# Layer 0 of a two-layer graph network: four graphs ahead of the attention heads in place of two

**Profile.** The page is one execution under the profiler, slowest core; times in us unless marked ns, Lnnn a source line. Parts: engine busy times, 40 slices in busy tenths (PEclk is TensorE's granted clock), DMA queues, the critical chain, the costliest instruction groups (busy, mean ns, idle before and its releaser), DMA issues.

```text
span 700.4 us, 22085 instructions
## 1 busy us (share of the span) xinstructions
PE 667.0 (95%) x5940; PEld 612.0 (87%) x5940; DVE 603.6 (86%) x2160; ACT 564.4 (81%) x1677; POOL 404.5 (58%) x778
## 2 busy tenths in 40 slices
PE   7679999999999999999999999999999999999973
PEld 7579999999999999999999999999999999999862
DVE  2478999999999999999999999999999999999861
ACT  2438888888888888889888888888888888888881
POOL 1134666655666566557666665666666556665442
PEclk9789999999999999999999999999999999999997
DMA  7165666677666667766666677666667766664550
GB/s 225 46 151 131 165 166 163 176 195 170 160 158 166 162 165 188 195 150 160 165 162 165 172 195 171 159 161 163 164 162 188 191 154 162 163 164 122 139 122 30
DMA packets 88149, 111.44 MB, mean 159 GB/s; under 512 B 12352, under 2 KB 55360, under 8 KB 88128
## 3 DMA queue, kind: packets, MB, share of 16 engines
q1 hardware_dynamic: 87312, 110.67, 61.7%
q10 hardware_dynamic: 816, 0.53, 0.2%
HBM read 35.66 MB, written 8.39 MB: 63 GB/s over the span
## 4 chain that ended last, share of the span: by engine, by line
PE 88%; SPq 3%; DVE 3%; issue 2%; ACT 1%; POOL 1%; DMA 1%; POOLq 0%; DVEq 0%; ACTq 0%
PE work L514 51%; PE pT_ps L523 16%; PE score_ps L607 9%; PE oT_ps L590 9%; PE work L523 2%; PE work L666 2%; SPq L359 1%; DVE masked L882 1%; DMA bk_col<-in_L_gnn_bk 1%; SPq L352 0%; ACT probs L746 0%; POOL rstd L423 0%; SPq L346 0%; DMA stacks<-parts 0%; DVE wo_lo L846 0%
## 5 line engine op out<-in xcount | busy, mean ns | idle before, releaser
L746 ACT ACTIVATE probs<-masked,neg_max 128x256 f32<-128x256 f32 x512 | 256.1, 504 | 48.0 <-POOL neg_max L443 45.5
L882 DVE CUSTOM_DVE_ANT_0 masked<-score_ps,adj_heads 128x256 f32<-128x256 f32 x512 | 192.9, 414 | 4.1 <-PE score_ps L607 1.5
L443 POOL TENSOR_SCALAR neg_max<-row_max 128x2 f32<-128x2 f32 x256 | 62.5, 248 | 164.7 <-DVE row_max L882 159.3
L523 PE MATMUL pT_ps<-ident,probs 128*128 128x128 f32 x1024 | 154.8, 274 | 1.1 <-ACT probs L746 0.9
L523 PEld LDWEIGHTS pT_ps<-ident,probs 128*128 128x128 f32 x1024 | 116.8, 140 | 15.0 <-ACT probs L746 11.8
L753 ACT COPY pT<-pT_ps 128x512 f32<-128x512 f32 x192 | 111.3, 581 | 20.1 <-PE pT_ps L523 19.9
L607 PE MATMUL score_ps<-stacks 128*128 128x256 f32 x512 | 113.5, 303 | 3.2 <-DMA stacks<-parts 2.9
L746 ACT ACTIVATION_READ_ACCUMULATOR probs<-masked,neg_max 128x1 f32 x512 | 97.6, 191 | 0.0
L607 PEld LDWEIGHTS score_ps<-stacks 128*128 128x128 f32 x512 | 77.7, 190 | 16.8 <-issue 12.3
L590 PE MATMUL oT_ps<-pT,v 128*32 128x256 f32 x1024 | 68.5, 385 | 1.3 <-ACT pT L753 1.3
L455 POOL TENSOR_TENSOR p0T_lo<-p0m,p0T_hi 128x512 fp32r<-128x512 f32 x32 | 41.3, 1292 | 35.0 <-ACT p0T_hi L813 35.0
(11 more groups left out here) (119 smaller groups left out, 2176.5 us busy)
## 6 DMA issues: line engine op xcount, KB each, us to landing
stacks<-parts SPq DMA_DIRECT2D x512, 128.0 KB, 2.5
xT<-in_xT SPq DMA_DIRECT2D x32, 256.0 KB, 3.6
adj_front<-in_adjT SPq DMA_DIRECT2D x32, 256.0 KB, 3.8
x<-in_x SPq DMA_DIRECT2D x32, 256.0 KB, 4.1
adj_heads<-in_adj SPq DMA_DIRECT2D x32, 256.0 KB, 4.1
out_x<-out SPq DMA_DIRECT2D x32, 256.0 KB, 2.6
wq_sb<-in_L_gnn_Wq_w SPq DMA_DIRECT2D x1, 256.0 KB, 3.5
wk_sb<-in_L_gnn_Wk_w ACTq DMA_DIRECT2D x1, 256.0 KB, 4.1
```

The costliest lines, as they stand in the source:

```text
L443: nc.gpsimd.tensor_scalar(neg_max[:, h, :], row_max[:, h, :], -SCALE, 0.0, ALU.mult, ALU.add).then_inc(neg_max_done, 1)
L523: mm = nc.tensor.transpose(dst[:, a, c * P:(c + 1) * P], src[:, c, a * P:(a + 1) * P], ident[:])
L746: nc.scalar.activation(probs[h % RING][:, c, :], masked[h % RING][:, c, :], ACT.Exp, bias=neg_max[:, h, c:c + 1], scale=SCALE, accum_out=r ...
L882: nc.vector.tensor_tensor_reduce(masked[h % RING][:, c, :], score_ps[h % 2][:, c, :], adj_heads[g.parity][:, c, :], 1.0, LOWEST, ALU.mult, ...
```

**Timings so far.**

| | us |
|---|---|
| median of 3 runs (lowest, highest) | 701.61 (701.48, 703.46) |
| the profiled execution: time, span | 702.35, 700.4 |
| PE / PEld busy | 667.0 (95%) / 612.0 (87%) |
| DVE busy | 603.6 (86%) |
| ACT busy | 564.4 (81%) |
| POOL busy | 404.5 (58%) |
| chain that ended last, PE's share | 88% |

**Task.**

```python
# layer 0: one head, weights masked by adj, no scale
query, key, value = x @ Wq.T + bq, x @ Wk.T + bk, x @ Wv.T + bv
weight = adj * exp(query @ key.T)
x = layernorm(x + (weight / weight.sum(-1)) @ value)
# layer 1: eight heads of 32, scores multiplied by 2*adj
q, k, v = (heads(x @ W.T + b) for W, b in ...)
attn = softmax((q @ k.T) * 32**-0.5 * (adj + adj))
x = layernorm(x + (attn @ v) @ Wo.T + bo)
```

**Patch.** Layer 0 runs for graph t+4 (`AHEAD = 4`) in place of t+2, so that its stats0, rstd0 and norm0 now belong to graph t+3 (`previous`), and `x1` has four buffers. The loop's body holds four steps in place of two, 6 times in place of 14. The fill is one list for each engine in which each stage names its graph, in place of whole steps; while filling, v0, a0 and the first graph's x1T, q and k use other PSUM banks. Biases of single columns come laid out by the host in one tensor: one DMA in place of twelve. The low parts of wq1, wk1, wv1 and wo1 are made by POOL. For the last graph, the low part of oT and the last normalisation are made by DVE, the store goes in two halves, and PE runs transposes without use ahead of y.

```diff
+UNROLL = 4
+AHEAD = 4
 TENSOR_ORDER = """
 scores:0 transpose:0 v1 w
 scores:1 transpose:1
 scores:2 x1T transpose:2 attend_last
-scores:3 q r
-scores:4 s0
-scores:5 transpose:3 k
-scores:6 transpose:4 v0 transpose:5 y
+scores:3 q
+scores:4 r transpose:3
+scores:5 s0 k transpose:4 transpose:5 v0
+scores:6 y
 scores:7 attend_first transpose:6 a0 transpose:7
 """
 VECTOR_ORDER = """
-mask:0 copy:0 stats0 v1 norm0 rsum
-mask:1 w x1T copy:1
-mask:2 copy:2
-mask:3 rows oT
-mask:4 copy:3 q
-mask:5 copy:4 p0m k copy:5
-mask:6 h1 v0 copy:6 stats1
-mask:7 copy:7 h0
+copy:0
+mask:0 stats0 v1
+mask:1 w rsum x1T
+mask:2
+mask:3 copy:1 rows copy:2 oT
+mask:4 norm0 q
+mask:5 copy:3 copy:4 p0m k copy:5
+mask:6 copy:6 copy:7 h1 v0 stats1
+mask:7 h0
 """
-TENSOR_FILL = {
-    -3: "setup:m0 setup:w_bias",
-    -2: "setup:keys w s0 v0 a0",
-    -1: "w setup:out_bias x1T q s0 k v0 a0",
-}
+TENSOR_FILL = """
+setup:m0 setup:w_bias w:0 setup:keys s0:0 v0:0 w:1 warm a0:0 s0:1 v0:1 w:2 x1T:0 s0:2 v0:2 a0:1 w:3 k:0 q:0 s0:3 a0:2
+v0:3 setup:out_bias a0:3
+"""
-    -2: "setup:wv0 w setup:wq1 p0 setup:wk1 p0T v0 xT",
+xT:0 xT:1 setup:m0 w:0 setup:wv0 p0:0 p0T:0 v0:0 w:1 xT:2 p0:1 xT:3 w:2 setup:wq1 v0:1 p0T:1 setup:wk1 x1T:0 v0:2 p0:2
...
-        FIRST_LOOPED, PAIRS = 1, (B - 4) // 2
+        FIRST_LOOPED, LOOPS = 3, (B - AHEAD - 3) // UNROLL
...
-                    for tile, b in ((bq1_col, bq1), (bk1_col, bk1)):
-                        for r in range(PER_GROUP):
-                            sp.dma_start(tile[HD * r:HD * r + HD, :], b.rearrange("(r g d) -> r d g", g=GROUPS, d=HD)[r]).then_inc(layer1_landed, 16)
...
+                    if final(tail):
+                        keep_warm(pT_ps[0], 2 * WARM)
...
+                    if final(tail):
+                        for gr in range(GROUPS):
+                            nc.vector.tensor_tensor(oT_sb[:, gr, :], oT_ps[:, gr, :], r_sb[:, gr, :], ALU.mult).then_inc(oT_done, 1)
+                        for gr in range(GROUPS):
+                            dve.wait_ge(oT_hi_done, tail.count(1, gr + 1))
+                            lo = lo_part(oT_lo[:, gr, :], oT_sb[:, gr, :], oT_hi[:, gr, :])
+                        lo.then_inc(oT_lo_done, 1)
```

More of the change, by code:

```diff
@@ L65 @@
 copy:0
-exp:0 w copy:1 x1T copy:2
+exp:0 w copy:1 x1T
 exp:1
-exp:2 q r
-exp:3 p0 oT copy:3 k p0T
-exp:4 copy:4 v0 xT copy:5
+exp:2 q r copy:2
+exp:3 oT copy:3 p0 k copy:4 p0T
+exp:4 v0 copy:5 xT
 exp:5
@@ L98 @@
 SPLIT = tuple(name for name in SETUP if name not in BY_TENSOR[1:])
+LO_BY_POOL = ("wq1", "wk1", "wv1", "wo1")
+LO_BY_DVE = tuple(name for name in SETUP if name not in LO_BY_POOL)
 WARM_UP = 24
-TENSOR_FILL = {
-    -3: "setup:m0 setup:w_bias",
-    -2: "setup:keys w s0 v0 a0",
-    -1: "w setup:out_bias x1T q s0 k v0 a0",
-}
-SCALAR_FILL = {
-    -3: "xT setup:m0",
-    -2: "setup:wv0 w setup:wq1 p0 setup:wk1 p0T v0 xT",
[L108 to L119, removed]
+WARM = 6
+AHEAD = 4
+STAGE_GRAPH = {"xT": AHEAD + 1, "xT_lo": AHEAD + 1, "load": AHEAD + 1, "load_x": AHEAD + 1,
+               **dict.fromkeys(("w", "s0", "v0", "a0", "p0", "p0T", "rows", "p0m", "h0", "x_plus", "p0T_lo"), AHEAD),
+               **dict.fromkeys(("stats0", "rstd0", "norm0"), AHEAD - 1),
+               **dict.fromkeys(("x1T", "q", "k", "load_adj", "stack"), 1)}
+TENSOR_FILL = """
+setup:m0 setup:w_bias w:0 setup:keys s0:0 v0:0 w:1 warm a0:0 s0:1 v0:1 w:2 x1T:0 s0:2 v0:2 a0:1 w:3 k:0 q:0 s0:3 a0:2
+v0:3 setup:out_bias a0:3
+"""
+SCALAR_FILL = """
+xT:0 xT:1 setup:m0 w:0 setup:wv0 p0:0 p0T:0 v0:0 w:1 xT:2 p0:1 xT:3 w:2 setup:wq1 v0:1 p0T:1 setup:wk1 x1T:0 v0:2 p0:2
+setup:wv1 k:0 w:3 p0T:2 setup:wo1 q:0 p0:3 p0T:3 xT:4 v0:3
+"""
+VECTOR_FILL = """
+setup:m0 setup:w_bias w:0 setup:keys rows:0 setup:wv0 p0m:0 v0:0 w:1 rows:1 h0:0 stats0:0 rows:2 p0m:1 norm0:0 w:2 v0:1
+x1T:0 h0:1 stats0:1 p0m:2 v0:2 k:0 w:3 rows:3 norm0:1 q:0 p0m:3 h0:2 stats0:2 v0:3 setup:out_bias norm0:2 h0:3
+"""
+GPSIMD_FILL = """
+x_plus:0 xT_lo:0 xT_lo:1 p0T_lo:0 xT_lo:2 x_plus:1 rstd0:0 xT_lo:3 p0T_lo:1 setup:wq1 setup:wk1 x_plus:2 setup:wv1
+rstd0:1 p0T_lo:2 setup:wo1 p0T_lo:3 x_plus:3 rstd0:2 xT_lo:4
+"""
+SYNC_FILL = """
+load:0 load_x:0 load_x:1 load:1 layer1 load_adj:0 load_x:2 load:2 load:3 load_x:3 load:4 load_x:4 stack:0
+"""
 TRANSPOSED = ("L0_gnn_Wv_w", "L1_gnn_Wq", "L1_gnn_Wk", "L1_gnn_Wv", "L1_gnn_Wo")
@@ L158, in started, with build @@
         return not self.peeled or self.offset >= 0
-def build(nc, x, adj, xT, adjT, wq0, bq0, wk0, bk0, wv0, bv0, wq1, bq1, wk1, bk1, wv1, bv1, wo1, bo1, out):
+def build(nc, x, adj, xT, adjT, bias_columns, wq0, wk0, wv0, bv0, wq1, wk1, wv1, wo1, bo1, out):
     ctx = ExitStack()
@@ L175, in build @@
         ident = sb("ident", [P])
-        bq0_col, bk0_col, bq1_col, bk1_col, bv1_col = (sb(n, [C]) for n in ("bq0_col", "bk0_col", "bq1_col", "bk1_col", "bv1_col"))
+        columns = sb("columns", [5, C])
+        bq0_col, bk0_col, bq1_col, bk1_col, bv1_col = (columns[:, i] for i in range(5))
         bv0_row, bo1_row = sb("bv0_row", [D]), sb("bo1_row", [D])
@@ L199, in build @@
         h0 = sb("h0", [C, D])
-        x1 = [sb(f"x1_{i}", [C, D]) for i in range(2)]
+        x1 = [sb(f"x1_{i}", [C, D]) for i in range(UNROLL)]
         x1T_hi, x1T_lo = sb("x1T_hi", [C, N], F32R), sb("x1T_lo", [C, N], F32R)
@@ L238, in build, with filling @@
         work = [bank(f"work{i}") for i in range(3)]
[L241 to L244, removed]
+        def filling(g):
+            return g.peeled and g.offset < AHEAD
+        v1_ps, r_ps, w_ps, s0_ps, y_ps = work[0], work[0], work[1], work[2], work[2]
+        v0_ps = lambda g: work[0] if filling(g) else work[1]
+        a0_ps = lambda g: [bank[:].rearrange("p a b -> p (a b)") for bank in (pT_ps if filling(g) else (work[2], work[1]))]
+        first = lambda g: g.peeled and g.offset == 0
+        final = lambda g: g.peeled and g.offset == B - 1
+        x1T_ps = lambda g: oT_ps if first(g) else work[2]
+        q_ps = lambda g: score_ps[0] if first(g) else work[1]
+        k_ps = lambda g: score_ps[1] if first(g) else work[0]
         x_landed, xT_landed, adjf_landed, adjh_landed = (
@@ L291, in build, with fill @@
         block = ctx.enter_context(nc.Block())
-        setup_ps = {"m0": work[0], "w_bias": pT_ps[0], "keys": pT_ps[1], "out_bias": score_ps[0]}
+        setup_ps = {"m0": work[0], "w_bias": pT_ps[0], "keys": pT_ps[1], "out_bias": oT_ps}
         setup_src = {n: setup_ps["m0"] if n == "m0" else natural[n] for n in SPLIT}
-        def order_of(t, steady, fill={}):
-            return (fill.get(t.offset, steady) if t.peeled else steady).split()
+        def fill(setup, step, order):
+            for item in order.split():
+                name, _, n = item.partition(":")
+                if name in ("setup", "warm"):
+                    setup(n or name)
+                else:
+                    step(Graph(0, int(n) - STAGE_GRAPH[name]), [name])
         def wait_setup(eng, g, name):
             if g.peeled and g.offset == 0:
-                eng.wait_ge(setup_copied, SETUP.index(name) + 1)
-        FIRST_LOOPED, PAIRS = 1, (B - 4) // 2
+                if name in LO_BY_POOL:
+                    eng.wait_ge(layer1_lo_done, LO_BY_POOL.index(name) + 1)
+                else:
+                    eng.wait_ge(setup_copied, LO_BY_DVE.index(name) + 1)
+        FIRST_LOOPED, LOOPS = 3, (B - AHEAD - 3) // UNROLL
         def pipeline(eng, step):
-            for t in range(-3, FIRST_LOOPED):
+            for t in range(FIRST_LOOPED):
                 step(Graph(0, t))
-            with eng.Fori(0, PAIRS) as loop:
-                for u in range(2):
+            with eng.Fori(0, LOOPS) as loop:
+                for u in range(UNROLL):
                     step(Graph(loop, FIRST_LOOPED + u))
-            for t in range(FIRST_LOOPED + 2 * PAIRS, B + 1):
+            for t in range(FIRST_LOOPED + UNROLL * LOOPS, B + 1):
                 step(Graph(0, t))
@@ L360, in stack, with step, load, load_nodes @@
                                      f32(parts[HD * r:HD * r + HD, q_part:k_part + 1:k_part - q_part, :, :])).then_inc(stacked[g.parity][r], 16)
[L362 to L372, removed]
+            def step(t, order=("load", "load_x", "load_adj", "stack", "store")):
+                coming, mid, tail = t + (AHEAD + 1), t + 1, t + (-1)
+                def load():
+                    before = coming + (-2)
+                    if before.started:
+                        sp.wait_ge(xT_hi_done, before.count())
+                        sp.nop(nofuse=True)
+                        sp.wait_ge(xT_lo_done, before.count())
                     sp.nop(nofuse=True)
-                    load_xT(nxt)
-                    if (nxt + (-2)).started:
-                        sp.wait_ge(p0m_done, (nxt + (-2)).count())
+                    load_xT(coming)
+                    if before.started:
+                        sp.wait_ge(p0m_done, before.count())
                     sp.nop(nofuse=True)
[L378 to L381, removed]
```

(146 more changed lines are left out.)

151 lines of the change are left out of this document (87 added, 64 removed).

**After the run.** Slower: a run takes 6.3% more time than it did.

The changed kernel takes 747.25 us (median of 4 runs, 746.21 to 750.06), the kernel before 702.18; the ratio is 1.0635 (95% interval 1.0611 to 1.0659). The profiled spans are 745.3 and 700.4 us. The page of the changed kernel: busy time by engine, the instruction queues, and the chain that ended last.

The account below looks back on a forecast made before the run. TensorE was taken to bound the steady steps. First mask at 44, 28 steps 562, four without layer 0 60 and 3.5 put the last attend at 670; 12 behind it, less 1, plus 1, gave 682 us, range 674 to 692.

Parts of the forecast that it names:

- The steady step stays at 20.1 us: Steady loop steps: TensorE busy throughout and no matmul removed, so a step stays at 20.1 us; 28 full steps give 562.
- 626 us from the first mask to the last attend: Middle stretch: 28 full steps 562 us, four steps without layer 0 60, then 3.5 to the last attend.
- First mask at 44: Fill: first mask estimated at 44 us, before 46.06, with layer 0 of two more graphs in TensorE's idle and slow time.
- layer 0 start sooner: Fill: the chain loses the wait for a small bias DMA, landed at 17.55 us, that held layer 0's exponential.
- 15 us for a step without layer 0: Last four steps: 14.4 us of TensorE each, taken as 15 with some waiting; four of them 60.
- 12 us behind the last attend: End: 16.1 us falls to 12; y from 2.92 to near 1.5, VectorE in place of GpSimd saving some 2.
- From span to time: End of the sum: 1 us added to go from the profiled span to the measured time.
- The way to the other side: Steady steps: new order makes TensorE wait, 1.0 us in 28 steps costs 28, time 710 us; chance of slower 0.05.

**Why the prediction was wrong.**

The prediction was 682 us with a range of 674 to 692; the kernel took 747.25, 45 us more than before. The loss has two causes, neither of them in the idea of working further ahead; but that idea did not win anything either. The loop's body of four steps makes each return to its top cost 4 to 5.5 us: with the loop written out the changed kernel took 726.13. And norm0, layer 0's normalisation on VectorE, was put beside a long operation of GpSimd: with norm0 two heads earlier the kernel took 720.65. With both causes removed it took 701.87 against 702.78 before.

**"The steady step stays at 20.1 us."** This is the step that failed most. It rested on TensorE being busy all the time and on the change adding no matmul. Its 20.08 us was the shorter of two kinds of step, 20.07 and 20.30 in turn. And that TensorE is busy all the time is a statement about the old order: a full engine stays full only while the others deliver in time. The changed step took 20.65 us and every fourth one 24.5 to 26.2. The prediction set 626 us from the first mask to the last attend; it took 674.3 (before 638.3).

The long steps: the change of the loop's body from two steps to four was in the diff, and the sum had no term for it. In the kernel before, with only the body made four steps long, six returns took 34.8 us more and the kernel 736.11, while TensorE's first scores waited 18.8 us on nothing that an engine or a transfer had to finish. With no loop at all those waits were gone, although instructions still came in all along (49 packets on queue q8, against 64 with the loop). In the kernel before, with its body of two steps, no instruction packet moved between 110 and 640 us. The Trainium skill ("Runtime: NRT & Kernel Launch", section "Instruction fetch mechanics") says that instructions are prefetched in sequence only, in blocks of 16 KiB, and that a taken branch whose target is not held any more has to fetch it before execution goes on. The traces agree in the main: 1.05 MB in the 64 packets of q8 is 16.4 kB each (those of q14, 0.60 MB in 73, are half as large), and the cost comes at the return only. What each engine holds, no run here shows. TensorE is the engine that comes last at a return: from 100 to 640 us its matmuls and weight loads alone have waits on nothing that the profile shows, and VectorE stands waiting for its scores. These first waits are 15.5 of the 23.3 us. Some of the rest is clock: in three of the five long steps TensorE's granted clock fell from 1.00 to 0.50 (2.4 to 1.2 GHz) for 3.4 us after it had stood still, and those took 25.07 to 26.23 us, the other two 24.50 and 24.61.

The 0.5 us of the ordinary step: norm0 was moved on VectorE to a place where GpSimd computes oT_lo. There it took 888 ns a tile on average against 410 before; q's low part came late, and layer 0's value product v0 waited for it 25 times, 11.8 us. When GpSimd computed only two columns of oT_lo, norm0 took 461 ns at the same place and the step 19.97 us. The Trainium skill ("SBUF — State Buffer", section "Terms") says that VectorE and GpSimd arbitrate for one pair of ports, held for a whole instruction, and that the loser blocks. By that rule, the trace agrees: of norm0's two tiles the one begun ahead of an oT_lo of 1.40 us took 0.41, and the one begun while oT_lo ran took 1.39 and ended 0.15 us behind it; with oT_lo out of the way the two take 0.73 together.

**"First mask at 44."** It came at 59.17, before at 45.98. The prediction counted TensorE's idle time in the fill as room for two more graphs. The busy times do not tell which engine set the limit, as VectorE's rose by 13.4 us and TensorE's by 12.6. The windows of the changed kernel and then of the kernel before, each up to its first mask (PE, PEld, DVE, ACT, POOL):

```profile
0.00:59.17 59.17, 44.52 (x292) 42.33 (x292) 32.26 (x83) 20.82 (x47) 27.05 (x41) 0.89 0.45 129
```

```profile
0.00:45.98 45.98, 31.94 (x183) 29.78 (x184) 18.84 (x54) 14.35 (x33) 11.15 (x21) 0.83 0.45 129
```

The chain that ended last speaks for VectorE: up to the first mask it carries 22.9 us of that chain, before 6.9, and TensorE 15.5, before 15.3. A part of this is the contention of the steady step again, as GpSimd's busy time went from 11.15 to 27.05. Two pieces of the chain (start, us, what):

```profile
32.07 2.60 DVE x L1109 x2
...
47.45 1.42 DVE scratch L1023
```

Each of them runs beside GpSimd operations of 1.27 to 1.45 us; without one norm0 (the first) takes 0.73 and `scratch` 0.41 a piece. Nor did layer 0 start sooner, as the prediction had it, when the bias transfer was gone: ScalarE's list takes the second graph's xT before m0, and its transfer took 7.11 us in the chain. The first exponential started at 20.51, before at 18.18. No run took a part of the fill alone, so how the 13 us divide is argued from the trace and not shown.

**"15 us for a step without layer 0."** The last four steps took 74.9 us together, 18.7 each. The prediction added up the engines' work, of which none was full (75 us of this stretch hold 61.7 of TensorE, 53.0 of VectorE and 59.7 of ScalarE), and left out the queue: 16 stack transfers that SP issues at 0.64 us each, 10.3 us, and 2.5 to 2.9 to land. The chain at the end of the changed kernel goes through them (start, us, what):

```profile
701.99 0.60 SPq L375
702.62 0.77 SPq L375
703.44 2.53 DMA stacks<-parts
706.15 0.10 ACT parts L889
```

A second buffer for the parts changed these steps by 2 us only (72.8), so that one wait is not the limit; the same transfers hold the scores as well.

**"12 us behind the last attend."** It took 11.8, before 16.1. The output projection y took 1.68 us in place of 2.92, at a granted clock of 1.00 in place of 0.50; 0.55 us in place of 1.43 passed ahead of it, in which VectorE in place of GpSimd made the low part; and what follows y, the last normalisation and the store, took 6.1 in place of 8.1. From span to time the sum added 1 us, where the page of the kernel before has 702.35 - 700.4, or 2.0.

**The way to the other side** was named rightly in kind, TensorE waiting in each steady step and priced at 28 us, but held for a case of 1 in 20; no cause was named for it, and two were at work. With both causes removed the time from the first mask to the last attend is 627.6 us against the 626 of the prediction. That these agree is in part luck, as the last four steps took 71.7 of it in place of 60. What was gained in the middle (10.8) and at the end (4.2) went to the later first mask (14.1).

**What to carry to other kernels.**

A change of a loop's body has a price of its own: look in the trace for one long step in each turn whose wait is on "issue" and for instruction packets that go on moving through the loop, and try the loop alone before judging what it was changed for. When stages of VectorE are put in another order, look at what GpSimd does at the new place: the same instruction can take twice as long there, and it counts when a full engine waits for its result. Room that TensorE has idle in a fill is no room for more work if the chain through the fill goes over another engine; here that is read from the chain and was not tried by a run.

**What the runs showed of the hardware that was not expected.**

- With a body of four steps, each return to the loop's top cost 2.3 to 7.1 us over the ordinary step of the same kernel; with a body of two steps at most about 0.2. In 16 of the 26 returns of the five kernels with such a body TensorE's granted clock fell from 1.00 to 0.50 for 3.4 or 6.8 us after the wait, and these cost 3.8 to 7.1 us; the ten without the drop cost 2.3 to 4.6.
- norm0, 128x256 in fp32 from SBUF to SBUF, took 0.73 us for two tiles without a long operation of GpSimd beside it and 1.71 with one. Before the change the same price was paid elsewhere: p0m, layer 0's masked weights, took 1205 ns beside oT_lo and now takes 699 without it, so the contention is not new, it moved from a stage that ScalarE waited for and TensorE did not to one that TensorE waits for.
